# A two-layer early-fusion forward pass: the first batch's router inside the last attention steps, one set of moments for both norms, and the experts of one batch under the router of the other

**Profile.** One profiled execution on the slowest core, in us unless ns is written; L12 is line 12 of the kernel. 1 busy time (PEld: TensorE's weight loads), 2 busy tenths in 40 slices (PEclk: granted clock), 3 DMA queues, 4 the chain that ended last, 5 costly groups with the idle time before them and its releaser, 6 DMA issues.

```text
span 318.5 us, 3625 instructions
## 1 busy us (share of the span) xinstructions
PE 254.2 (80%) x1292; PEld 146.9 (46%) x1292; DVE 151.9 (48%) x340; ACT 130.4 (41%) x343; POOL 53.8 (17%) x66
## 2 busy tenths in 40 slices
PE   0977159398998889946897997999688699888985
PEld 0653036274443334425555334568476465333344
DVE  5431042429886770153697526315543436676024
ACT  1340113341287667714414413146301345667761
POOL 7777777200000000011110000000011202000000
PEclk9995558979999999995778759599977959999999
DMA  7210170001000000000000000000000000000001
GB/s 251 83 14 2 16 314 2 1 20 57 1 1 3 1 1 3 0 1 2 0 1 0 0 0 2 0 0 0 3 1 1 2 1 0 2 3 1 3 25 49
DMA packets 3601, 6.89 MB, mean 22 GB/s; under 512 B 1584, under 2 KB 2784, under 8 KB 3456
## 3 DMA queue, kind: packets, MB, share of 16 engines
q1 hardware_dynamic: 2240, 6.37, 5.5%
q0 software_dynamic: 1344, 0.30, 1.1%
HBM read 6.00 MB, written 0.59 MB: 21 GB/s over the span
## 4 chain that ended last, share of the span: by engine, by line
PE 56%; DVE 14%; POOL 13%; ACT 8%; issue 7%; DMA 1%; POOLq 0%; DVEq 0%
POOL gat L442 12%; PE psum L772 8%; DVE neg_max L1200 8%; PE psum L762 6%; PE psum L642 6%; PE psum L740 5%; PE psum L636 4%; PE psum L710 4%; ACT prob L1016 3%; PE psum L711 3%; PE psum L558 3%; PE psum L687 2%; PE psum L791 2%; ACT out_t L1030 2%; PE psum L792 1%
## 5 line engine op out<-in xcount | busy, mean ns | idle before, releaser
L1200 DVE TENSOR_REDUCE neg_max<-psum 128x2 f32<-128x768 f32 x72 | 67.6, 956 | 39.1 <-PE psum L740 38.5
L1016 ACT ACTIVATE prob<-psum 128x384 f32<-128x384 f32 x144 | 62.0, 492 | 22.0 <-PE psum L762 21.2
L762 PE MATMUL psum<-q_t,k_t 49*128 49x384 f32 x144 | 39.1, 435 | 4.8 <-ACT prob L1016 4.7
L442 POOL DMA_INDIRECT gat<-rows,ix x42 | 40.0, 954 | 13.5 <-issue 12.4
L740 PE MATMUL psum<-k_t,q_t 48*128 48x384 f32 x144 | 32.6, 411 | 9.2 <-DVE neg_max L1200 5.9
L762 PEld LDWEIGHTS psum<-q_t,k_t 49*128 49x128 f32 x144 | 18.1, 185 | 33.7 <-ACT prob L1016 24.5
L772 PE MATMUL psum<-prob,v_sb 128*32 128x384 f32 x288 | 30.3, 497 | 2.2 <-ACT out_t L1030 1.5
L740 PEld LDWEIGHTS psum<-k_t,q_t 48*128 48x128 f32 x144 | 15.4, 190 | 20.0 <-DVE neg_max L1200 11.1
L449 POOL TENSOR_TENSOR rstd<-var_eps,half 128x3 f32<-128x3 f32 (+1 forms) x6 | 5.0, 835 | 105.1 <-DVE var_eps L1115 105.0
L642 PE MATMUL psum<-fc_sb,gelu 128*128 128x192 f32 x72 | 19.7, 446 | 1.8 <-DVE neg_max L1200 1.8
L466 POOL TENSOR_TENSOR att<-att,xn 128x192 f32<-128x192 f32 x6 | 3.5, 590 | 95.1 <-ACT att L1034 95.1
(11 more groups left out here) (167 smaller groups left out, 382.5 us busy)
## 6 DMA issues: line engine op xcount, KB each, us to landing
later_sb<-later SPq DMA_DIRECT2D x1, 1642.0 KB, 8.1
experts_sb<-experts SPq DMA_DIRECT2D x1, 966.0 KB, 4.7
fc_sb<-halves SPq DMA_DIRECT2D x1, 768.0 KB, 6.6
gelu<-halves SPq DMA_DIRECT2D x1, 768.0 KB, 7.9
gat<-rows,ix POOLq DMA_INDIRECT x42, 2.4
first_sb<-first SPq DMA_DIRECT2D x1, 640.0 KB, 4.5
first_sb<-second SPq DMA_DIRECT2D x1, 576.0 KB, 3.6
out<-att SPq DMA_DIRECT2D x6, 96.0 KB, 1.6
```

The lines of the kernel that those rows point to most:

```text
L442: nc.gpsimd.indirect_dma_start(out=dst, out_offset=None, in_=rows, in_offset=bass.IndirectOffsetOnAxis(ap=index, axis=0)).then_inc(done, 16)
L762: mm(psum[:, 4 + n % SCORES, 0:SEQ], k_t[rows, p, b * SEQ + kt * P:b * SEQ + (kt + 1) * P], q_t[rows, p, b * SEQ:(b + 1) * SEQ], start=Tru ...
L1016: act.activation(prob[:, head % PROBS, i, :], psum[:, 4 + n % SCORES, 0:SEQ], ACT.Exp, scale=float(HD) ** -0.5).then_inc(exp_ready, 1)
L1200: dve.tensor_reduce(neg_max[:, g % 3, i, 2 * half_of:2 * half_of + 2], psum[:, bank:bank + 2, 0:SEQ], AX_X, ALU.max, negate=True).then_inc ...
```

**Starting point.**

| quantity | value |
| --- | --- |
| median of 3 runs | 319.67 us (317.43 to 322.07) |
| profiled execution | 320.26 us, span 318.5 us |
| TensorE busy | 254.2 us (80%), mean granted clock 0.866 |
| VectorE busy | 151.9 us (48%) |
| ScalarE busy | 130.4 us (41%) |
| share of the chain that ended last | TensorE 56%, VectorE 14%, GpSimd 13%, ScalarE 8%, issue 7% |

**Computes.**

```python
h = h + attention(layernorm(h, eps=1e-5))                 # 12 heads of 16
x = layernorm(h, eps=1e-5)
logits = x @ w_router.T                                   # 4 experts
probs = softmax(logits)
gate, idx = top_k(probs.swapaxes(1, 2), 192)              # each expert takes half of the 384 tokens
y = layernorm(x, eps=1e-6) * gamma1 + beta1               # a second norm, of the normed rows
f = dispatch(y * in_mask[expert]) @ w1 + b1               # expert e sees the first 24, 48, 96 or 192 columns
x_mlp, q, k, v = split(f)                                 # 768 + 3 * 192
y2 = concat(gelu(x_mlp), attention(q, k, v))
h = h + x + combine(gate, (y2 @ w2 + b2) * out_mask)      # MLP part and attention part added
```

**Modification.** Batch 0's norms, router transposes, logits and softmax move into slots 28 to 36 of the first attention (of 39). The second norm's moments are no longer taken from the normed rows: they are worked out from the first norm's variance, and one GpSimd instruction makes both roots. Transposes, their copies, the output projection and the residual work on lumps of up to three tiles instead of one tile at a time, and the output leaves in four transfers instead of six. The comparisons of batch 0 surround the norms of batch 1. While batch 1 is routed TensorE runs batch 0's upward product, the first tile's projection and, new here, batch 0's downward product; batch 1's upward product and its downward product move into the twelve slots ahead of the second attention's first exponentials, one product or half a tile's downward product a slot. The weights of the output are formed once for both batches. ScalarE's list follows the same order.

```diff
+TURN_SLOT = 26
+PROJECT_SLOT = 28
+NORM_SLOT = 32
+X_SLOT = 33
+Y_SLOT = 34
+ROUTE_SLOT = 35
+LUMPS = ((0, 2), (2, 3))
...
+            for b in range(B):
+                root(3 + b, slice(b * TB, (b + 1) * TB), 2)
+            pool.wait_ge(weight_ready, 1)
...
+                project_tile(1, 1)
+                turn_chosen()
+                stacks(1, 0)
+                for t in range(2, NT):
                     project_tile(1, t)
-                    if t == 1:
-                        coefficients(1, 6)
-                        for f in range(MT):
-                            feed_forward_up(1, f)
-                            if f == 0:
-                                turn_chosen()
-                        pe.wait_ge(weight_ready, B)
-                        pe.wait_ge(gelu_ready, B * MT)
-                    if t >= 1:
-                        stacks(1, t - 1)
+                    stacks(1, t - 1)
...
+            def turn_lump(src, b, banks):
+                for p in range(TB):
+                    t = b * TB + p
+                    nc.tensor.transpose(psum[:, banks[0], p * P:(p + 1) * P], src[:, t, 0:P], eye)
+                    last = nc.tensor.transpose(psum[0:D2, banks[1], p * P:(p + 1) * P], src[:, t, P:D], eye)
+                last.then_inc(pe_turn, 1)
...
+                    if layer == 0 and use[0] == "O" and use[1] >= GROUPS - 2:
+                        pe.wait_ge(turned, turn_at["Y", 0] + 1)
...
+                if layer == 1:
+                    feed_forward_up(1, 0)
...
+                    if layer == 1 and 1 <= ahead < MT:
+                        feed_forward_up(1, ahead)
+                    if layer == 1 and MT <= ahead < AHEAD * TB:
+                        t, part_of = divmod(ahead - MT, 2)
+                        feed_forward_down(TB + t, range(part_of * MT // 2, (part_of + 1) * MT // 2))
+                    if values_due(step, i) is not None:
+                        weigh_values(*values_due(step, i))
+                    if slot == TURN_SLOT:
+                        turn_attention(0)
+                    for lump in range(2):
+                        if slot == PROJECT_SLOT + lump:
+                            project_output(0, lump)
+                    if layer == 0 and slot == X_SLOT:
+                        turn_router(0)
+                    if layer == 0 and slot == Y_SLOT:
+                        pe.wait_ge(norm_ready, GROUPS - 2)
+                        pe.wait_ge(rows_ready, GROUPS)
+                        turn_expert(0)
+                    if layer == 0 and slot == ROUTE_SLOT:
+                        logits(0)
+                turn_attention(1)
                 if layer == 0:
-                    for t in range(TB):
-                        turn_next(xn, "X", t)
-                    for t in range(TB):
-                        turn_next(y0, "Y", t)
-                    logits(0)
-                pe.wait_ge(norm_ready, GROUPS * (layer + 1))
-                turn_next(att, f"A{layer}", TB)
-                for t in range(TB, NT):
-                    if t + 1 < NT:
-                        turn_next(att, f"A{layer}", t + 1)
-                    if t >= TB + 2:
-                        pe.wait_ge((hid_ready, z_ready)[layer], t - 1)
-                    project_output(t, t % 2)
+                    gates_to_rows(0)
+                for lump in range(2):
+                    project_output(1, lump)
...
-            gates_to_rows(0)
-            pe.wait_ge(hid_ready, NT)
-            spread_gates(0)
-            for n in range(E * TB):
+            for e in range(E):
+                spread_gate(0, e)
+            for n in range(2 * TB):
                 count(0, n)
-            for t in range(TB, NT):
-                turn_next(xn, "X", t)
+            turn_router(1)
+            turn_expert(1)
+            for n in range(2 * TB, E * TB):
+                count(0, n)
             logits(1)
             pe.wait_ge(gate_all_ready, E)
             for n in range(8):
-                keep_clock(0)
-            coefficients(0, 0)
-            turn_chosen()
-            for t in range(TB, NT):
-                turn_next(y0, "Y", t)
-            pe.wait_ge(turned, turn_at["Y", NT - 1] + 1)
-            for f in range(MT):
+                keep_clock(1)
+            coefficients(0)
+            feed_forward_up(0, 0)
+            feed_forward_up(0, 1)
+            pe.wait_ge(in_qkv, 32)
+            project_tile(1, 0)
+            gates_to_rows(1)
+            feed_forward_up(0, 2)
+            spread_gate(1, 0)
+            spread_gate(1, 1)
+            feed_forward_up(0, 3)
+            spread_gate(1, 2)
+            spread_gate(1, 3)
+            for f in range(4, MT):
                 feed_forward_up(0, f)
-                if f == 0:
-                    gates_to_rows(1)
-                if f == 1:
-                    spread_gates(1)
-                if f >= MT - E:
-                    for n in range(TB):
-                        count(1, TB * (f - MT + E) + n)
-            pe.wait_ge(in_qkv, 32)
+                for n in range(2 * TB):
+                    count(1, 2 * TB * (f - 4) + n)
+            for t in range(TB):
+                feed_forward_down(t, range(MT))
+            coefficients(1)
             project_experts()
             attention(1)
...
+                if norms == 2:
+                    dve.tensor_scalar(var_eps[:, 1, span], mv[:, span, 1], 1.0 + 1e-6, 1e-5 * 1e-6, ALU.mult, ALU.add)
+                dve.tensor_scalar(var_eps[:, 0, span], mv[:, span, 1], 1e-5, None, ALU.add).then_inc(mv_ready, 1)
...
+            def both_norms(b):
                 tiles = range(b * TB, (b + 1) * TB)
-                normalised(2 + 2 * b, hid, xn, xn_ready, tiles)
-                dve.wait_ge(xn_ready, NT + (b + 1) * TB)
-                dve.tensor_tensor(acc[:, b * TB:(b + 1) * TB], hid[:, b * TB:(b + 1) * TB], xn[:, b * TB:(b + 1) * TB], ALU.add)
-                moments(xn, 1e-6, tiles)
-            def form_output(t, bank):
-                dve.wait_ge(fc2_done, t + 1)
-                link(dve.tensor_tensor(z[:, t, :], psum[:, bank, 0:D], weight_d[:, t, :], ALU.mult))
-                dve.tensor_tensor(z[:, t, :], z[:, t, :], acc[:, t, :], ALU.add).then_inc(z_ready, 1)
+                normalised(2 + b, hid, xn, xn_ready, tiles)
+                normalised(2 + b, hid, y0, y_ready, tiles, 1)
+            def add_normalised(b):
+                tiles = slice(b * TB, (b + 1) * TB)
+                dve.wait_ge(y_ready, (b + 1) * TB)
+                dve.tensor_tensor(acc[:, tiles], hid[:, tiles], xn[:, tiles], ALU.add).then_inc(sum_ready, 1)
...
+                    if layer == 0 and slot == ROUTE_SLOT + 1:
+                        softmax(0)
+                    if norm_due(step, i) is not None:
+                        normalise(norm_due(step, i))
+                    for lump in range(2):
+                        if slot == PROJECT_SLOT + lump:
+                            (add_residual, form_output)[layer](0, lump)
+                    if layer == 0 and slot == PROJECT_SLOT + 1:
+                        moments_of_sum(0)
+                    if layer == 0 and slot == NORM_SLOT:
+                        both_norms(0)
+                        add_normalised(0)
...
-            softmax(0)
-            for t in range(TB, NT):
-                add_residual(t, t % 2)
-            dve.wait_ge(hid_ready, NT)
-            moments(hid, 1e-5, range(TB, NT))
-            compare(0)
-            second_norm(1)
+            def project_experts():
+                low_parts(1, 0)
+                low_parts(1, 1)
+                add_normalised(1)
+                middle_stack(1, 0)
+                output_weights()
+                for t in range(2, NT):
+                    low_parts(1, t)
+                    middle_stack(1, t - 1)
+                middle_stack(1, NT - 1)
+            for lump in range(2):
+                add_residual(1, lump)
+            moments_of_sum(1)
+            for n in range(2 * TB):
+                compare(0, n)
+            both_norms(1)
+            for n in range(2 * TB, E * TB):
+                compare(0, n)
             choose(0)
-            normalised(5, xn, y0, y_ready, range(TB, NT))
-            expert_input(0, 0)
+            expert_input(0)
             softmax(1)
-            output_weights(0)
-            compare(1)
+            for n in range(E * TB):
+                compare(1, n)
             choose(1)
-            expert_input(1, 6)
-            output_weights(1)
-            project(1, 0, NT)
+            expert_input(1)
+            project_experts()
```

More of the change, by code:

```diff
@@ L63 @@
 SCORES = 3
-TURN_STEP = STEPS // 2 + 3
-LN2_STEP = STEPS
-LN3_STEP = STEPS + 1
+END = STEPS * TB + 3
+TURN_SLOT = 26
[5 more added lines that the diff above has]
+LUMPS = ((0, 2), (2, 3))
+TURN_BANKS = ((1, 3), (4, 5))
+Y_BANKS = (0, 2)
+LOGIT_BANK = (1, 7)
+ROW_BANK = (3, 7)
+SPREAD_BANKS = ((1, 3), (6, 7))
+COUNT_BANK = (6, 1)
+COEF_BANKS = ((1, 3), (4, 5))
```

(90 more changed lines are left out.)

442 lines of the change are left out of this document (205 added, 237 removed).

**Outcome.** Faster: a run takes 8.4% less time than it did.

The new kernel takes 292.3 us (median of 10, 290.51 to 294.51), the kernel before 320.49 us (median of 10). The ratio is 0.9161, 95% interval [0.9114, 0.9208]. Ratios here are formed from undisturbed executions alone (those within 1.5% of the fastest of the same kernel), so they can differ a little from the ratio of two medians.

What follows compares the result with a forecast made beforehand. The prediction took a serial chain between two attentions, with TensorE largely at a low clock, as the bound. Savings of 15 + 4.5 + 4 = 23.5 us off 319.7, some given back, made 298 us, range 289 to 307.

Steps and rivals of the forecast that it cites:

- First piece: First norm's moments to first upward product: batch 0's router moves under the first attention's last exponentials, saving 15 us.
- Second piece: Choice for batch 1, said to hold TensorE from 192.3 to 196.9 us: batch 0's downward product fills it, saving 4 to 5 us.
- Third piece: First downward tile to second attention's first exponentials: small portions in twelve slots replace tiles of about 3.9 us, saving 4 us.
- The other side: Slots 28 to 36 stall queues 10 us, low-clock upward products cost another 10: about 317 us; chance of slower 0.02.
- The lumps at the end: End of the kernel: fewer instructions, but the last tile waits for a larger copy, so nothing saved.

**Why the forecast of 298 us was near, and for which wrong reasons.**

The forecast was a gain of 23.5 us in three pieces and a range of 289 to 307 us. The time was 292.3 us. The direction and the size hold, but the number was near by luck: the first term was far too large, the last far too small, and the errors cancel.

**The main cause.** The order of the experts' products gives 16 of the 28 us, and the largest part that was shown by itself is the clock: TensorE no longer falls to 1.2 GHz between the first router and the second attention. With the experts' products put back in the old order the new kernel took 308.3 us instead of 292.3 us. Before, from 176 to 266 us, the mean granted clock was 0.81, which is 34 us at the low level; with the experts' products spread one or half a tile's downward product to a slot it is 1.00, none. What activity alone does was shown twice. Idle products in the waits of the old kernel, nothing moved, gave 310.1 us instead of 320.5 us. With batch 1's upward products in one block and its downward tiles whole the new kernel took 309.5 us (mean of its two undisturbed executions), and twelve idle products more, between the maxima, brought it to 297.3 us. The order gives more than the clock: the new kernel is 5.0 us faster than the one with whole tiles and idle products, and of the 21.9 us gained behind the first upward product idle products alone gave 11.9 us in the old kernel. How the rest splits between filled waits and other parts was not measured.

TensorE was 79.2 of 90.5 us busy in that stretch, so nearly all of the low level was paid. The Trainium skill ("TensorE: Matmul & The Clock Gate", section "HAM oscillation — how this bites in real kernels") puts the extra time at half of what is spent at the low level; by that rule the 34 us cost an estimated 17 us. No run here takes the clock alone, so this is not confirmed, but nothing speaks against it: idle products alone gave 10.4 us in the old kernel, net of the time of 25 of them, and with them 78 us of that stretch ran at 0.98.

**First piece, 15 us from batch 0's router leaving the chain: 4.4 us measured** (from the start to the first upward product, 173.91 against 169.56 us). The term was too large as it was added up: 10 us and 4 to 5 us, with 2 us of norms in between, make 12 to 13 us and not 15. Its parts were mis-sized as well.
- The comparisons were to start 10 us earlier and start 5.0 us earlier. With the first router behind the attention instead, and all else new, the chain from the attention's last copy to the comparisons was 20.3 us instead of 9.8 us, so 10.5 us do leave it. But the last attention steps grew by 4.9 us, where 3 us had been allowed. The move is worth 5.3 us in all (297.6 against 292.3 us). Another 1.35 us were lost ahead of the attention: the first maxima stand at 76.58 us, before at 75.23 us. This is not shown to be the change: they stand at 76.78 us in the old kernel with idle products and between 75.62 and 77.89 us in the variants of the new kernel, all with nothing altered up to there, so they drift from execution to execution.
- From the first count to the first coefficients it takes 14.3 us instead of 12.2 us. The norms of batch 1 in between are not the reason: with the same instructions there the kernel with the late router took 12.1 us and the one with whole tiles and idle products 11.6 us. In the new kernel's profiled execution TensorE ran the eight idle products ahead of the coefficients largely at the low level, in 5.34 us instead of 3.65 us, and the coefficients came 2.6 us behind the choice instead of 0.9 us. In the execution with 11.6 us the first upward product stands at 166.90 us, 7.0 us earlier than before, so the piece gives 4.4 to 7.0 us by execution.
- In the chain of the kernel before, a row at 175.98 us was read as the first upward product. It was the second; the first stood at 173.91 us. So the gap between coefficients and upward product was 3.1 us, and only 1.5 us of it could be and were saved, not 4 to 5.

**Second piece, 4.5 us from filling the second choice: 2.1 us measured, and the reason was wrong.** The forecast said that the choice for batch 1 holds TensorE from 192.3 to 196.9 us. The chain ran through VectorE there, but TensorE was busy with two tiles' projections for all but the last 0.6 us of it. A chain names who ends last, not who is idle. The lead grows by 2.1 us in this stretch, with the clock at 1.00 instead of 0.76 in it. There batch 0's downward product takes 6.05 us that stood behind the coefficients before, so the shorter stretch holds more work. Batch 0's downward product in that place with batch 1's tiles whole gave nothing measurable (309.5 us against 308.3 us without it), but its clock then stayed low in the second attention, which hides what the filling is worth.

**Third piece, 4 us from spreading the downward tiles: 15.2 us to the first exponentials and 4.6 us behind them.** This is the term that failed by most. The row of 3.90 us for one tile was taken as the price of each tile. It was the price at the low level; the same products take 2.0 us at the full one. The chain of the kernel before had it already: its four tiles ahead of the exponentials took 3.90, 3.51, 3.63 and 2.23 us for the same twelve products. The forecast named the clock as an uncertainty of 5 us either way, worked out its sum as if it stayed, and so left out the largest gain.

**The other side did not come.** The forecast named two ways to a slow kernel. The work in the last attention steps was to stall them by 10 us instead of 3; it cost 4.9 us. The dense stretch of upward products was to stay at the low clock; from 169.5 to 190.5 us it ran at 1.00.

**The lumps at the end, put at nothing:** from the last copy of the last head group to the end of the span it takes 10.1 us (282.13 to 292.2), before 8.4 us (310.09 to 318.5). They cost 1.7 us here, partly at a low clock: the last three tiles' products take 0.64 us a pair, before 0.33 us. With the same lumps and whole tiles with idle products this end took 9.2 us (285.53 to 294.7) at a better clock, so the lumps themselves cost an estimated 0.8 us. They were not run alone.

**What stays open.** The single set of moments was not run alone either. About 7 us of the 28 us are covered by neither the reordering of the experts (16 us) nor the router's move (5.3 us). Part of them may again be the clock: the new kernel with the experts in the old order spent an estimated 14 us at the low level where the kernel before spent 34. No run separates this.

**What to carry to other kernels.**

Before pricing a move of matmuls, look at the granted clock of each stretch and at how long the same product takes elsewhere: a product at twice its shortest time tells that the stretch stands at the low clock, and what a denser order gives is counted from the short time. Cheap idle products in the waits of the unchanged kernel measure that gain before anything is reordered; here they gave 10 us and pointed at the right place. And when work is moved under a loop that runs at its engines' limit, count what the loop grows by: the router's chain lost 10.5 us and the loop grew by 4.9 us. Compare such stretches in more than one execution: here the same instructions took 11.6 to 14.3 us.

**What the runs showed of the hardware.**

- TensorE fell to 1.2 GHz behind waits of 0.4 to 0.9 us, one after another: in the kernel before at 231 us, between scores that wait for maxima. The granted clock was 1.00 from 210 to 230 us, and no gap above 0.91 us stands in its timeline between 200 us and the fall.
- TensorE can stay at 1.2 GHz while it is busy without a gap. With whole tiles in the maxima it was busy for 38.88 of 39.0 us at a mean granted clock of 0.52, from 236 to 275 us, and only then came back. With twelve idle products in the maxima ahead of that stretch the attention ran at 1.00. What decides between the two the runs do not tell. The Trainium skill ("TensorE: Matmul & The Clock Gate", section "What's actually happening") says that activity releases the throttle; that long stretch does not agree with it.
- The eight idle products at the first choice ran largely at the low level themselves: sixteen instructions took 5.34 us, with a granted clock of 0.50 from 164 to 166 us, and the full level came back only as they ended. In the kernel with the late router the same instructions took 3.65 us, at a granted clock of 1.00.
